# Shift passes of an attention score loop on two 32-row tiles of one half of the rows

## The chip, the cores and the metric

The kernel runs on one core of one Trainium2 chip. The metric is the time of one execution on the device in microseconds, the median of several runs. A kernel is compared with the one before it on the same chip.

## The reference

Two layers on an input of 2 batches of 512 tokens with 128 features: cross-attention with 16 heads of 64, then a mixture of 8 experts of which each token takes two.

```python
def _L0_xattn_ref(x, latents, ...):          # x: context (2,154,128); latents: tokens (2,512,128)
    x = layer_norm(x, ln_m_g, ln_m_b)
    lat = layer_norm(latents, ln_l_g, ln_l_b)
    q = lat @ Wq
    kv = jnp.concatenate([x, lat], axis=1) @ Wkv
    k, v = jnp.split(kv, 2, axis=-1)
    ...
    dots = jnp.einsum('bhid,bhjd->bhij', q, k) * scale
    attn = jax.nn.softmax(dots, axis=-1)
    out = jnp.einsum('bhij,bhjd->bhid', attn, v)
    ...
    return out @ Wout

x = x + _L0_xattn_ref(ctx_1024, _layernorm(x), ...)
x = x + _L0_ffn_ref(_layernorm(x), ...)      # gate, softmax, top 2 of 8, relu(x W1 + b1) W2 + b2
```

All of it is fp32. A query sees 512 + 154 = 666 keys, and its softmax takes the largest score off first.

## The kernel before

**Steps and tiles.** Attention runs in 16 steps; a step is one pair of heads in one batch. The two heads of a pair lie on the two halves of the 128 rows (partitions): head 0 on rows 0 to 63, head 1 on rows 64 to 127. The 666 keys are six key tiles (`KT`) of 111 (`KP`). Scores are computed transposed, keys by queries, into the accumulator `sc` with two buffers (`kt % 2`) and a bank of 512 queries for each head.

**TensorE's order in a step** is written out by hand, and each engine's own code likewise; engines meet at semaphores alone. For each key tile, `dots` (line 379) issues three pairs of matmuls (line 395), products of the high and low parts of keys and queries. The first waits until the exponential of the tile two before has been read out of the same buffer (`exp_done`). Then come the two matmuls of line 401, called the **shift** here: they add the negative maximum of each query to the scores. `max_row` holds it spread over 64 rows for each head, with zeros in all but 4, and a matmul with `ones_r` sums these rows and so lays the maximum on all 111 keys. The last one raises `shifted`, on which ScalarE's `exponent` (line 681) waits.

After each key tile of step s comes a unit of the **lead** (`lead_next`, line 356): scores of step s + 1 from the high parts alone, two matmuls of 444 columns (units 0 to 3) or four of 222 (units 4 and 5), into `mx` or `xo` by turns. VectorE reduces each to partial maxima (`reduce_max`, line 837), and a unit waits until the reduction two before is done (`max_done`). Step 0 runs its first key tile ahead of the first unit; step 15 has no lead.

**The maxima.** `join_max` (line 851) joins the partial maxima into `neg_max`, of 2 x 64 columns with 4 in use for each head. TensorE turns it (`turn_max`, line 372), and VectorE's `spread_max` (line 856) multiplies the turned 128 columns with the selection `sel`, so that row 64 h + t of `max_row` holds the maxima of query tile t of head h and zeros elsewhere. GpSimd builds `sel` at the start (lines 1066 to 1070).

**The rest of a step** on TensorE: the projections for step s + 2 (lines 321 to 323, on all 128 rows), `turn_max`, the weighted sums `pv` (line 415, 111 rows and 64 columns on each half of the columns), and in between the sum of the exponentials (`total`). GpSimd adds up exponentials meanwhile, VectorE splits high and low parts and takes reciprocals. Behind step 15 come the output projection and the experts (`hidden`, `expert_out`).

Of the kernel before, what the change touches and what calls it, by code (L numbers as in the profile page):

```python
# [15 lines left out]
F32 = mybir.dt.float32  # L16
F32R = mybir.dt.float32r
# [5 lines left out]
P = 128  # L23
# [16 lines left out]
SCALE = HD ** -0.5  # L40

UNITS = 6
TURN = 64
RING = 11
QKB = 2
VH = KT // 2
# [34 lines left out]
def xattn_moe(nc, x, ctx_in, g_m, b_m, g_l, b_l, wq, wkv, wout, wg, w1, b1, w2, b2, out):  # L81
    with ExitStack() as stack:
# [14 lines left out]
        ident = sb("ident", [P, P])  # L97
        ident_r = sb("ident_r", [P, P], F32R)
        sel = sb("sel", [P, QT])
        sel2 = sb("sel2", [P, 2, QT])  # L100
        ones = sb("ones", [P, HD])
        ones_r = sb("ones_r", [P, KP], F32R)
# [17 lines left out]
        k_pair = sb("k_pair", [P, QKB, 2, J], F32R)  # L120
        v_sb = sb("v_sb", [P, 2, KT, 2 * P])
        part_max = sb("part_max", [P, 2, 2, QT])
        neg_max = sb("neg_max", [P, 2, TURN], F32R)
        max_row = sb("max_row", [P, 2, N], F32R)
        probs = sb("probs", [P, RING, 2, N])
        psum_acc = sb("psum_acc", [P, 2, 2, N])
# [192 lines left out]
        def _(pe):  # L319
# [52 lines left out]
            def turn_max(n, bank=sc[:, 1, 1, :]):  # L372
                pe.wait_ge(neg_ready, n + 1)
                if n == 0:
                    pe.wait_ge(ident_ready, 1)
                pe.matmul(bank[:, 0:P], neg_max[:, :, :].rearrange("p h c -> p (h c)"), ident_r[:, :],  # L376
                          start=True, stop=True).then_inc(neg_turned, 1)

            def dots(s, kt):
                if kt == 0:  # L380
                    later = min(s + 2, STEPS) if s >= 1 else 1
                    pe.wait_ge(q_lo_done, later)
                    pe.wait_ge(k_lo_done, 2 * later)
                e = s * KT + kt
                if e >= 2:
                    pe.wait_ge(exp_done, e - 1)
                if kt == 1 and s >= 1:
                    pe.wait_ge(row_done, s + 1)
                    if s == 2:
                        pe.wait_ge(kv_ready, 4)  # L390
                at = slice(kt * KP, (kt + 1) * KP)
                for k_part, q_part in ((0, 0), (0, 1), (1, 0)):
                    for h in range(2):
                        r = slice(h * HD, (h + 1) * HD)
                        pe.matmul(sc[0:KP, kt % 2, h, :], k_pair[r, s % QKB, k_part, at],  # L395
                                  q_pair[r, s % QKB, q_part, :], start=(k_part + q_part == 0), stop=False)
                if kt == 0:
                    pe.wait_ge(row_done, s + 1)
                for h in range(2):
                    r = slice(h * HD, (h + 1) * HD)  # L400
                    mm = pe.matmul(sc[0:KP, kt % 2, h, :], ones_r[r, :], max_row[r, s % 2, :],  # L401
                                   start=False, stop=True)
                mm.then_inc(shifted, 1)
# [108 lines left out]
            for s in range(STEPS - 1):  # L512
                made = s + 2 < STEPS
                ahead = 0 if s else 1
                for kt in range(ahead):
                    dots(s, kt)
                for kt in range(ahead, KT):
                    dots(s, kt)
                    lead_next(s + 1, kt - ahead)
                if ahead:  # L520
                    lead_next(s + 1, KT - 1)
                if made:
                    pe.wait_ge(exp_done, s * KT + KT - 1)
                    if batch_of(s + 2) == 0:
                        pe.wait_ge(wqk_split, pair_of(s + 2))
                    elif s == 2:
                        pe.wait_ge(kv_lo_pool, 3)
                    project_q(s + 2)
                    project_k(s + 2, 0, sc[:, 0, 1, :])
                    pe.wait_ge(exp_done, s * KT + KT)  # L530
                    project_k(s + 2, 1, sc[:, 1, 0, :])
                else:
                    pe.wait_ge(tail_loaded, 16 * 4)
                    pe.wait_ge(max_done, (s + 2) * UNITS - 1)
                    out_project(0, x1_ps[0], range(PAIRS))
                if v_half(s):
                    if v_weights(v_half(s)[0]) > 0:
                        pe.wait_ge(wv_split, v_weights(v_half(s)[0]))
                    pe.wait_ge(max_done, (s + 2) * UNITS - 1)
                    project_v(*v_half(s))  # L540
                pe.wait_ge(exp_done, s * KT + KT)
                if s == 1:
                    pe.wait_ge(max_done, (s + 2) * UNITS)
                    for n in range(QT):
                        mm = turn_inputs(1, n, pj[:, n * P:(n + 1) * P])
                    mm.then_inc(norm_turned, 1)
                    for n in range(QT, QT + CT):
                        at = P + (n - QT) * CP
                        mm = turn_inputs(1, n, sc[:, 1, 1, at:at + CP])
                    mm.then_inc(norm_turned, 1)  # L550
                turn_max(s + 1)
                if s > HALVED:
                    total(s - 1)
                for kt in range(KT):
                    if kt == SUM_AT and 1 <= s <= HALVED:
                        if s == 1:
                            pe.wait_ge(kv_ready, 3)
                        total(s - 1)
                    pv(s, kt)
# [66 lines left out]
            s = STEPS - 1  # L626
            for kt in range(KT):
                dots(s, kt)
            pe.wait_ge(sum_copied, s - 1)
            total(s - 1)  # L630
            for kt in range(3):
# [171 lines left out]
        def _(dve):  # L803
# [46 lines left out]

            def join_max(n):
                dve.wait_ge(max_done, UNITS * (n + 1))
                dve.tensor_reduce(neg_max[:, :, 0:QT], part_max[:, :, :, :].rearrange("p a h t -> p h t a"),
                                  AX.X, ALU.min).then_inc(neg_ready, 1)

            def spread_max(n, bank=sc[:, 1, 1, :]):
                dve.wait_ge(neg_turned, n + 1)
# [19 lines left out]
                dve.reciprocal(at, at).then_inc(recip_done, 1)  # L877

            chained(dve.memset(moments[:, :, :, :], 1.0))
            dve.memset(neg_max[:, :, :].bitcast(F32), 0.0)  # L880

            def input_tiles(b):
                return [(t, x_tok[:, b, t, :]) for t in range(QT)] + \
# [41 lines left out]
                variance(1, 0, QT)  # L925
                variance(1, QT, QT + CT)

            dve.wait_ge(sel_ready, 1)
            spread_max(0, mx[:, 0, :])
            k_low(1, 1, mx[:, 1, :])  # L930
            q_low(1, pj)
# [121 lines left out]
        def _(pool):  # L1053
            pool.memset(ident[:, :], 0.0).then_inc(setup_p, 1)
            pool.memset(earlier[:, :, :], 1.0).then_inc(setup_p, 1)
            pool.memset(half_power[:, :], -0.5).then_inc(setup_p, 1)
            pool.memset(sel2[:, :, :], 0.0).then_inc(setup_p, 1)
            pool.memset(ones[:, :], 1.0).then_inc(ones_ready, 1)
            pool.memset(ones_h[:, :], 1.0).then_inc(ones_ready, 1)
            pool.memset(ones_r[:, :].bitcast(F32), 1.0).then_inc(ones_ready, 1)  # L1060
# [2 lines left out]
                               base=0, pattern=[[-1, P]], channel_multiplier=1).then_inc(consts, 1)  # L1063
            pool.affine_select(out=earlier[:, :, :], in_=earlier[:, :, :], compare_op=ALU.is_ge, fill=0.0,
                               base=-1, pattern=[[1, E], [-1, E]], channel_multiplier=0).then_inc(consts, 1)
            pool.affine_select(out=sel2[:, :, :], in_=sel2[:, :, :], compare_op=ALU.not_equal, fill=1.0,
                               base=0, pattern=[[-TURN, 2], [-1, QT]], channel_multiplier=1).then_inc(consts, 1)

            pool.wait_ge(consts, 3)
            pool.tensor_tensor(sel[:, :], sel2[:, 0, :], sel2[:, 1, :], ALU.add).then_inc(sel_ready, 1)  # L1070
            pool.tensor_copy(ident_r[:, :], ident[:, :]).then_inc(ident_ready, 1)

# [143 lines left out]
```

## Time and profile before

| | us |
|---|---|
| median of 3 runs | 345.45 (345.3 to 345.55) |
| the profiled execution | 345.02 |
| its span in the trace | 343.3 |
| TensorE busy (matmuls) | 336.5 |
| VectorE busy | 271.0 |
| GpSimd busy | 253.9 |
| ScalarE busy | 193.6 |

The busy time of a matmul group is a union, so two matmuls that run on two halves of the rows count once, and it tells how long some matmul was under way, not whether the next could have started sooner. What a pass costs is therefore read from starts: how long after one pass the next one begins. A row of the timeline merges neighbours of one line; its start is that of the first, and a narrow window shows a pass alone.

### The profile page before, as it was taken

Reading aid. Unit: us, or ns where it says so; the run is one execution under the profiler, and the core shown is the slowest. Engines: PE = TensorE matmul, PEld = TensorE weight load, DVE = VectorE, ACT = ScalarE, POOL = GpSimd, SP = SyncE. Lnnn points to the kernel's source line nnn. Section 1 sums busy time; section 2 is a strip of 40 time slices with the busy share of each in tenths; the row PEclk is TensorE's granted clock in tenths of the full one; section 3 lists DMA queues with packets and bytes.
Section 4 is the critical chain, followed back from the end, with each engine's and each line's share of the span. In section 5 each row is a group of like instructions: output and inputs, shape, how many; then the busy total and the mean of one; then the engine's idle time right before and its main releaser. Section 6 shows DMA issues by size and latency. Waiting matters only on the chain.

```text
span 343.3 us, 6128 instructions
## 1 busy us (share of the span) xinstructions
PE 336.5 (98%) x2351; PEld 231.3 (67%) x2351; DVE 271.0 (79%) x430; ACT 193.6 (56%) x257; POOL 253.9 (74%) x163
## 2 busy tenths in 40 slices
PE   7899999999999999999999999999999999999996
PEld 6675657574757566575747565665684478999896
DVE  5989757988999999999879797979728998267333
ACT  2464768484947567584849485665803544045341
POOL 5639999999999999999999899989884772110000
PEclk9999999999999999999999999999999999999999
DMA  4730000000010000000000000000000000000000
GB/s 127 212 97 2 0 0 4 0 17 0 2 31 17 15 2 0 3 1 2 0 17 2 1 0 17 0 2 0 2 3 0 1 32 1 2 0 2 31 3 31
DMA packets 6713, 5.81 MB, mean 17 GB/s; under 512 B 743, under 2 KB 5789, under 8 KB 6685
## 3 DMA queue, kind: packets, MB, share of 16 engines
q1 hardware_dynamic: 6389, 5.29, 5.0%
q8 instruction: 19, 0.31, 0.4%
q10 hardware_dynamic: 296, 0.13, 0.1%
q14 instruction: 9, 0.07, 0.1%
HBM read 4.89 MB, written 0.52 MB: 16 GB/s over the span
## 4 chain that ended last, share of the span: by engine, by line
PE 94%; DVE 2%; ACT 1%; DMA 1%; issue 0%; POOL 0%; DVEq 0%
PE xo L415 25%; PE sc L395 21%; PE mx L619 8%; PE sc L401 6%; PE sc L321 6%; PE sc L323 5%; PE sc L322 5%; PE mx L352 3%; PE xo L352 3%; PE mx L506 2%; PE xo L506 2%; PE xo L424 2%; PE mx L322 1%; PE mx L321 1%; PE mx L323 1%; PE xo L430 1%
## 5 line engine op out<-in xcount | busy, mean ns | idle before, releaser
L1144 POOL TENSOR_TENSOR psum_acc<-psum_acc,probs 111x1024 f32<-111x1024 f32 x63 | 161.4, 2561 | 9.3 <-DVE psum_acc L866 1.9
L688 ACT ACTIVATE probs<-sc 111x1024 f32<-111x1024 f32 x96 | 98.2, 1027 | 18.9 <-PE sc L401 11.4
L415 PE MATMUL xo<-probs,v_sb 111*64 111x512 f32 x384 | 88.2, 596 | 0.0
L395 PE MATMUL sc<-q_pair,k_pair 64*111 64x512 f32 x576 | 85.9, 401 | 0.8 <-ACT v_sb L678 0.4
L395 PEld LDWEIGHTS sc<-q_pair,k_pair 64*111 64x111 f32 x576 | 44.6, 171 | 29.1 <-issue 12.2
L415 PEld LDWEIGHTS xo<-probs,v_sb 111*64 111x64 f32 x384 | 26.2, 137 | 42.3 <-issue 38.7
L877 DVE RECIPROCAL recips<-recips 128x128 f32<-128x128 f32 x64 | 54.0, 904 | 0.0
L843 DVE TENSOR_REDUCE part_max<-mx 128x2 f32<-128x888 f32 x32 | 34.6, 1081 | 18.0 <-PE mx L352 16.6
L1144 POOL TENSOR_TENSOR psum_acc<-probs 111x1024 f32<-111x1024 f32 x16 | 38.4, 2398 | 8.0 <-ACT probs L688 8.0
L704 ACT COPY recips<-xo 128x512 f32<-128x512 f32 x16 | 9.4, 585 | 56.8 <-PE xo L424 48.8
L401 PE MATMUL sc<-max_row,ones_r 64*111 64x512 f32 x192 | 38.2, 390 | 0.0
L779 ACT ACTIVATE probs<-sc,cols 128x512 f32<-128x512 f32 x32 | 21.5, 686 | 28.3 <-PE sc L323 28.0
L843 DVE TENSOR_REDUCE part_max<-xo 128x2 f32<-128x888 f32 x30 | 32.5, 1084 | 1.8 <-PE xo L352 0.3
L1023 DVE SCALAR_TENSOR_TENSOR x_tok<-mx,score,x_tok 128x128 f32<-128x128 f32 x62 | 17.3, 340 | 20.5 <-PE mx L619 20.3
L619 PEld LDWEIGHTS mx<-w_sb,probs 128*128 128x128 f32 x248 | 29.9, 191 | 2.0 <-issue 0.8
L1151 POOL TENSOR_TENSOR o_t<-o_t,recips 128x512 f32<-128x512 f32 x16 | 20.6, 1290 | 13.5 <-DVE recips L877 13.5
L619 PE MATMUL mx<-w_sb,probs 128*128 128x128 f32 x248 | 30.2, 275 | 0.0
L871 DVE TENSOR_TENSOR acc_lo<-psum_acc,acc_hi 111x1024 f16<-111x1024 f32 x13 | 24.9, 1919 | 1.2 <-ACT acc_hi L698 1.2
L401 PEld LDWEIGHTS sc<-max_row,ones_r 64*111 64x111 f32 x192 | 17.1, 170 | 5.2
L352 PE MATMUL mx<-k_pair,q_pair 64*128 64x444 f32 (+1 forms) x128 | 18.2, 318 | 0.6 <-ACT k_pair L673 0.5
L847 DVE TENSOR_REDUCE part_max<-mx 128x4 f32<-128x888 f32 x16 | 17.3, 1082 | 1.4
L858 DVE TENSOR_TENSOR max_row<-sc,sel 128x512 fp32r<-128x512 f32 x15 | 10.4, 691 | 9.7 <-PE sc L376 9.6
(179 smaller groups left out, 521.2 us busy)
## 6 DMA issues: line engine op xcount, KB each, us to landing
w_raw<-in_L_ffn_W SPq DMA_DIRECT2D x8, 128.0 KB, 2.4
x_tok<-in_x SPq DMA_DIRECT2D x2, 256.0 KB, 3.1
wv_raw<-in_L_xattn_Wkv SPq DMA_DIRECT2D x4, 128.0 KB, 3.4
wout_sb<-in_L_xattn_Wout SPq DMA_DIRECT2D x1, 512.0 KB
wqk_raw<-in_L_xattn_Wq SPq DMA_DIRECT2D x7, 64.0 KB, 2.0
wqk_raw<-in_L_xattn_Wkv SPq DMA_DIRECT2D x7, 64.0 KB, 2.1
out<-x_tok SPq DMA_DIRECT2D x1, 256.0 KB, 2.0
out<-x_tok SPq DMA_DIRECT2D x2, 128.0 KB, 1.7
```

The lines of the kernel that those rows point to most:

```text
L321: pe.matmul(out_ap, st_hi, mv_hi, start=True, stop=False)
L352: mm = pe.matmul(to, q_pair[r, n % QKB, 0, t * P:(t + 1) * P], k_pair[r, n % QKB, 0, k_cols(u >= QT)], start=True, stop=True)
L395: pe.matmul(sc[0:KP, kt % 2, h, :], k_pair[r, s % QKB, k_part, at], q_pair[r, s % QKB, q_part, :], start=(k_part + q_part == 0), stop=False)
L401: mm = pe.matmul(sc[0:KP, kt % 2, h, :], ones_r[r, :], max_row[r, s % 2, :], start=False, stop=True)
L415: mm = pe.matmul(o_ps[h * HD:(h + 1) * HD, :], v_sb[0:KP, s // 2 % 2, kt, at:at + HD], probs[0:KP, e % RING, h, :], start=(kt == 0), stop= ...
L619: mm = pe.matmul(y_ps(g, t)[:, t * P:(t + 1) * P], relu_ring[:, (g * HC + c) % FR, t * P:(t + 1) * P], w2_sb[:, e * HC + c, :], start=(c = ...
L688: act.activation(probs[0:KP, e % RING, :, :], sc[0:KP, kt % 2, :, :], ACT.Exp).then_inc(exp_done, 1)
L779: act.activation(relu_ring[:, n % FR, :], hid_ps[:, n % 4, :], ACT.Relu, bias=cols[:, n % (E * HC):n % (E * HC) + 1]).then_inc(relu_done, 1)
L843: dve.tensor_reduce(part_max[:, 0, :, u], banks[:, :, 0:KW], AX.X, ALU.max, negate=True) \
L871: dve.tensor_tensor(acc_lo[0:KP, :, :], psum_acc[0:KP, s % 2, :, :], acc_hi[0:KP, :, :], ALU.subtract).then_inc(acc_lo_done, 1)
L877: dve.reciprocal(at, at).then_inc(recip_done, 1)
L1144: pool.tensor_tensor(psum_acc[0:KP, s % 2, :, :], first, probs[0:KP, e % RING, :, :], ALU.add) \
```

## The change

The constant `TURN` goes from 64 to 32, and `neg_max` gets a second copy (`COPIES = 2`), so its 128 columns are four groups of 32: copy 0 for head 0 and head 1, copy 1 for head 0 and head 1. `join_max` writes both copies, with two reductions. Turned and spread, `max_row` then has the maxima of head h on rows 32 h (copy 0) and 64 + 32 h (copy 1). The selection is built with the four groups, with one more small sum on GpSimd.

The shift leaves `dots` and becomes a function of its own, with a side: its two matmuls, for head 0 and head 1, take 32 rows each of one half, rows 0 to 31 and 32 to 63 for side 0, rows 64 to 95 and 96 to 127 for side 1. In the loop even key tiles use side 1, between `dots` and the lead as before; odd key tiles use side 0, behind the lead. Step 0's first tile and all of step 15 use side 1.

```diff
-TURN = 64
+TURN = 32
+COPIES = 2
...
-        neg_max = sb("neg_max", [P, 2, TURN], F32R)
+        neg_max = sb("neg_max", [P, COPIES, 2, TURN], F32R)
...
+            def shift(s, kt, side):
+
                 if kt == 0:
                     pe.wait_ge(row_done, s + 1)
                 for h in range(2):
-                    r = slice(h * HD, (h + 1) * HD)
+                    r = slice(side * HD + h * TURN, side * HD + (h + 1) * TURN)
                     mm = pe.matmul(sc[0:KP, kt % 2, h, :], ones_r[r, :], max_row[r, s % 2, :],
                                    start=False, stop=True)
                 mm.then_inc(shifted, 1)
...
                 for kt in range(ahead):
                     dots(s, kt)
+                    shift(s, kt, 1)
                 for kt in range(ahead, KT):
                     dots(s, kt)
+                    if kt % 2 == 0:
+                        shift(s, kt, 1)
                     lead_next(s + 1, kt - ahead)
+                    if kt % 2:
+                        shift(s, kt, 0)
...
             for kt in range(KT):
                 dots(s, kt)
+                shift(s, kt, 1)
...
-                dve.tensor_reduce(neg_max[:, :, 0:QT], part_max[:, :, :, :].rearrange("p a h t -> p h t a"),
-                                  AX.X, ALU.min).then_inc(neg_ready, 1)
+                for d in range(COPIES):
+                    ins = dve.tensor_reduce(neg_max[:, d, :, 0:QT],
+                                            part_max[:, :, :, :].rearrange("p a h t -> p h t a"), AX.X, ALU.min)
+                ins.then_inc(neg_ready, 1)
...
-            pool.affine_select(out=sel2[:, :, :], in_=sel2[:, :, :], compare_op=ALU.not_equal, fill=1.0,
-                               base=0, pattern=[[-TURN, 2], [-1, QT]], channel_multiplier=1).then_inc(consts, 1)
+            pool.affine_select(out=sel4[:, :, :, :], in_=sel4[:, :, :, :], compare_op=ALU.not_equal, fill=1.0,
+                               base=0, pattern=[[-2 * TURN, COPIES], [-TURN, 2], [-1, QT]],
+                               channel_multiplier=1).then_inc(consts, 1)
 
             pool.wait_ge(consts, 3)
+            pool.tensor_tensor(sel2[:, :, :], sel4[:, 0], sel4[:, 1], ALU.add).then_inc(sel_ready, 1)
+            pool.wait_ge(sel_ready, 1)
             pool.tensor_tensor(sel[:, :], sel2[:, 0, :], sel2[:, 1, :], ALU.add).then_inc(sel_ready, 1)
```

TensorE, step 1, from the second key tile (odd) to the lead behind the third, before. `q_pair`, `k_pair` are the scores (line 395), `max_row`, `ones_r` the shift (401); the rows with `mx` or `xo` are the lead (352).

```order
L395 MATMUL sc<-q_pair,k_pair 111x512 [waits row_done,exp_done]
L395 MATMUL sc<-q_pair,k_pair 111x512 x5
L401 MATMUL sc<-max_row,ones_r 111x512 x2
L352 MATMUL xo<-k_pair,q_pair 128x444 [waits k_hi_done,o_copied]
L352 MATMUL xo<-k_pair,q_pair 128x444
L395 MATMUL sc<-q_pair,k_pair 111x512 [waits exp_done]
L395 MATMUL sc<-q_pair,k_pair 111x512 x5
L401 MATMUL sc<-max_row,ones_r 111x512 x2
L352 MATMUL mx<-k_pair,q_pair 128x444 [waits k_hi_done,max_done]
```

The same place in the changed kernel, where these lines are 397, 406 and 354:

```order
L397 MATMUL sc<-q_pair,k_pair 111x512 [waits row_done,exp_done]
L397 MATMUL sc<-q_pair,k_pair 111x512 x5
L354 MATMUL xo<-k_pair,q_pair 128x444 [waits k_hi_done,o_copied]
L354 MATMUL xo<-k_pair,q_pair 128x444
L406 MATMUL sc<-max_row,ones_r 111x512 x2
L397 MATMUL sc<-q_pair,k_pair 111x512 [waits exp_done]
L397 MATMUL sc<-q_pair,k_pair 111x512 x5
L406 MATMUL sc<-max_row,ones_r 111x512 x2
L354 MATMUL mx<-k_pair,q_pair 128x444 [waits k_hi_done,max_done]
```

The odd tile's shift has moved behind the lead and the lead's wait, and the next tile's scores follow it at once; the even tile's shift stands where it stood.

VectorE at the end of a step's maxima, before: the last reductions, the join (line 853), the low parts of queries and keys, the spreading (858).

```order
L847 TENSOR_REDUCE part_max<-xo 128x2x2 [waits mx_ready]
L853 TENSOR_REDUCE neg_max<-part_max 128x2x4 [waits max_done]
L827 SCALAR_TENSOR_TENSOR q_pair<-sc,q_pair 128x512 [waits q_hi_done]
L834 TENSOR_TENSOR k_pair<-sc,k_pair 128x444 [waits k_hi_done]
L858 TENSOR_TENSOR max_row<-sc,sel 128x512 [waits neg_turned]
```

And in the changed kernel:

```order
L858 TENSOR_REDUCE part_max<-xo 128x2x2 [waits mx_ready]
L865 TENSOR_REDUCE neg_max<-part_max 128x2x4 [waits max_done]
L865 TENSOR_REDUCE neg_max<-part_max 128x2x4
L838 SCALAR_TENSOR_TENSOR q_pair<-sc,q_pair 128x512 [waits q_hi_done]
L845 TENSOR_TENSOR k_pair<-sc,k_pair 128x444 [waits k_hi_done]
L871 TENSOR_TENSOR max_row<-sc,sel 128x512 [waits neg_turned]
```

A second join stands ahead of the low parts; the rest of the order is unchanged.

## Rows read from the trace of the kernel before

**Rows 1.** The page, parts 1 and 4: busy times, and the chain by engine.

```profile
PE 336.5 (98%) x2351; PEld 231.3 (67%) x2351; DVE 271.0 (79%) x430; ACT 193.6 (56%) x257; POOL 253.9 (74%) x163
...
PE 94%; DVE 2%; ACT 1%; DMA 1%; issue 0%; POOL 0%; DVEq 0%
```

**Rows 2.** Windows, one score loop: length; busy PE, PEld, DVE, ACT, POOL (instructions); clock; DMA.

```profile
83.37:90.46 7.09, 7.09 (x66) 5.51 (x64) 5.85 (x6) 5.83 (x7) 6.95 (x5) 1.00 0.01 2
```

**Rows 3.** Timeline of that loop, narrow windows, TensorE: start us, us, engine line, shapes.

```profile
84.15 0.40 PE L401 MATMUL sc<-max_row,ones_r 64*111 64x512 f32 x2
84.38 0.37 PE L352 MATMUL mx<-k_pair,q_pair 64*128 64x444 f32 x2
84.58 0.40 PE L395 MATMUL sc<-q_pair,k_pair 64*111 64x512 f32 x2
```

**Rows 4.** Timeline, the step's entry: weighted sums, then scores, with weight loads (PEld).

```profile
82.41 1.03 PE L415 MATMUL xo<-probs,v_sb 111*64 111x512 f32 x4
82.84 0.60 PE L415 MATMUL xo<-probs,v_sb 111*64 111x512 f32 x2
83.37 0.17 PEld L395 LDWEIGHTS sc<-q_pair,k_pair 64*111 64x111 f32 x2 [0.81 <-issue]
83.37 0.48 PE L395 MATMUL sc<-q_pair,k_pair 64*111 64x512 f32 x2
83.69 0.62 PE L395 MATMUL sc<-q_pair,k_pair 64*111 64x512 f32 x4
```

**Rows 5.** Timeline, the loop's exit: two short leads, then projections.

```profile
90.14 0.28 PE L352 MATMUL xo<-k_pair,q_pair 64*128 64x222 f32 x2
90.24 0.29 PE L352 MATMUL xo<-k_pair,q_pair 64*128 64x222 f32 x2
90.46 0.50 PE L321 MATMUL sc<-kv_hi,wqk_hi 128*128 128x512 f32 x1
90.80 0.39 PE L322 MATMUL sc<-kv_lo,wqk_hi 128*128 128x512 f32 x1
```

**Rows 6.** Timeline, an expert's output, the 8-row bias, the next expert.

```profile
288.65 0.39 PE L619 MATMUL mx<-w_sb,probs 128*128 128x128 f32 x2
288.76 0.28 PE L619 MATMUL mx<-w_sb,probs 128*128 128x128 f32 x1
288.97 1.15 PE L592 MATMUL xo<-b_sb,psum_acc 8*128 8x128 f32 x8
290.39 0.40 PE L322 MATMUL sc<-kv_lo,w_hi 128*128 128x512 f32 x1
```

**Rows 7.** Timeline, the scores' transposes to 8 columns, the next expert's second matmul.

```profile
285.25 0.60 PE L585 MATMUL xo<-ident,score 128*8 128x128 f32 x4
...
285.93 0.39 PE L322 MATMUL sc<-kv_lo,w_hi 128*128 128x512 f32 x1
```

**Rows 8.** Timeline of the loop: first and third exponential, weights of the third tile.

```profile
84.59 1.03 ACT L688 ACTIVATE probs<-sc 111x1024 f32<-111x1024 f32 x1 [0.51 <-PE sc L401]
85.67 0.27 PEld L395 LDWEIGHTS sc<-q_pair,k_pair 64*111 64x111 f32 x4 [0.19 <-ACT probs L688]
86.92 1.03 ACT L688 ACTIVATE probs<-sc 111x1024 f32<-111x1024 f32 x1 [0.17 <-PE sc L401]
```

**Rows 9.** Timeline of the last step's loop, TensorE.

```profile
263.47 0.41 PE L401 MATMUL sc<-max_row,ones_r 64*111 64x512 f32 x2
264.07 0.94 PE L395 MATMUL sc<-q_pair,k_pair 64*111 64x512 f32 x6 [0.19 <-ACT probs L688]
```

**Rows 10.** Timeline: VectorE behind the loop, and GpSimd at the start.

```profile
91.68 0.17 DVE L853 TENSOR_REDUCE neg_max<-part_max 128x8 fp32r<-128x16 f32 x1
92.10 0.69 DVE L827 SCALAR_TENSOR_TENSOR q_pair<-sc,q_pair 128x512 fp32r<-128x512 f32 x1 [0.24 <-ACT q_pair L669]
...
2.27 0.20 POOL L1070 TENSOR_TENSOR sel<-sel 128x4 f32<-128x4 f32 x1
5.03 1.03 POOL L1084 TENSOR_TENSOR rstd<-var_eps,half_power 128x4 f32<-128x4 f32 x1 [2.32 <-DVE var_eps L888]
```

More of the change, by code:

```diff
@@ L99, in xattn_moe @@
         sel = sb("sel", [P, QT])
+        sel4 = sb("sel4", [P, 2, 2, QT])
         sel2 = sb("sel2", [P, 2, QT])
@@ L375, in turn_max @@
                     pe.wait_ge(ident_ready, 1)
-                pe.matmul(bank[:, 0:P], neg_max[:, :, :].rearrange("p h c -> p (h c)"), ident_r[:, :],
+                pe.matmul(bank[:, 0:P], neg_max[:, :, :, :].rearrange("p d h c -> p (d h c)"), ident_r[:, :],
                           start=True, stop=True).then_inc(neg_turned, 1)
@@ L879, in _ @@
             chained(dve.memset(moments[:, :, :, :], 1.0))
-            dve.memset(neg_max[:, :, :].bitcast(F32), 0.0)
+            dve.memset(neg_max[:, :, :, :].bitcast(F32), 0.0)
             def input_tiles(b):
@@ L926, in second_moments @@
                 variance(1, QT, QT + CT)
-            dve.wait_ge(sel_ready, 1)
+            dve.wait_ge(sel_ready, 2)
             spread_max(0, mx[:, 0, :])
@@ L1056, in _ @@
             pool.memset(half_power[:, :], -0.5).then_inc(setup_p, 1)
-            pool.memset(sel2[:, :, :], 0.0).then_inc(setup_p, 1)
+            pool.memset(sel4[:, :, :, :], 0.0).then_inc(setup_p, 1)
             pool.memset(ones[:, :], 1.0).then_inc(ones_ready, 1)
```

## The prediction

> **What bounds the kernel now.** I read the page first: TensorE is busy 98% of the span, and it holds 94% of the chain of work that ended last [rows 1]. So a change to TensorE's stream is a change to the time, unless another engine is close behind. Then the windows of one step of attention. Its score loop (six key tiles) lasts 7.09 us, with TensorE busy throughout at a granted clock of 1.00; ScalarE and VectorE are each busy 5.8 of them [rows 2]. A busy TensorE may still be waiting inside, so I went to starts of passes in the timeline. A pass is a pair of matmuls, one on rows 0 to 63 and one on rows 64 to 127, that start together. A pass of 512 columns is followed by the next after 0.23 us (shift at 84.15, lead at 84.38), a lead of 444 columns after 0.20 [rows 3]. A whole key tile (three score passes, one shift, one lead) is therefore 4 x 0.23 + 0.20 = 1.12 us. Six of them, of which the last two have two short lead passes of 0.10 each [rows 5] in place of one, make 6.72 us. The rest of the 7.09 is 0.19 at the entry (next part) and about 0.15, rounding left aside, of waiting for exponentials: the weights of tile 2 wait 0.19 us for ScalarE, and in turn ScalarE's third exponential waits 0.17 us for a shift [rows 8]. TensorE and ScalarE thus hold each other in a ring with hardly any slack, through two score buffers.
>
> **What a change of tile shape costs.** This is the term that decides, and three places of the trace have it. At a step's entry the tiles go from 111 rows by 64 columns to 64 rows by 111 columns: the last weighted-sum pass starts at 82.84 and the first score pass at 83.37, 0.53 later, where such passes follow each other after 0.43 (82.41 to 82.84); the next one starts at 83.69, after 0.32 instead of 0.23 [rows 4]. That is 0.10 + 0.09 = 0.19 us. At the loop's exit the tiles go from 64 rows to 128: 0.22 instead of 0.10, then 0.34 instead of 0.23, together 0.23 us [rows 5]. The third place has a 32-row tile: the expert bias, with 8 rows. The experts' matmuls before it follow each other after 0.11 (288.65, 288.76), and the bias starts at 288.97, 0.21 after the last; from its first matmul to the second matmul of what follows are 1.42 us, where eight passes of 0.11 and one of 0.23 are 1.12 [rows 6]. Two changes cost 0.40 us, 0.20 each. What becomes late is the same each time: the weights, which otherwise load under the matmul before, start only when that one has run out, and the trace names no releaser but "issue" (0.81 us without a load at the entry) [rows 4]. Against it stands one place: the scores' transposes are narrower in columns (8) with all 128 rows, and there 0.68 us pass where four passes of 0.11 and one of 0.23 are 0.67 [rows 7]. So not every new size costs; each change in the number of rows in these rows does.
>
> The change makes each shift pass a pair of 32-row tiles between 64-row passes. No row shows 64 beside 32, so the price of a change lies between 0 and 0.23 (what could be gained lies in the overlap, the first rival). I take 0.19, the row in which 64-row score passes are what comes next, with the same weights of 111 columns.
>
> The Trainium skill, page "TensorEngine Tiling (Array Packing)", Tiling Modes, Key Properties, speaks against this change: it says that going to another tiling mode, and not only to another tile, drains TensorE, and it lists 64-row and 32-row tiles as two modes. By that rule the sum is the one below; without it, that of the first rival. Rows 4 to 6 agree with it for other pairs of modes; for this pair no row does or doesn't.
>
> **The sum.** Steps 1 to 14 have two changes of shape each today, at entry and exit. With the change every shift has one before and one after it; an even tile's lies between scores and lead, an odd tile's between lead and the next tile's scores, and the last one's exit takes the place of today's exit. That is 13 instead of 2, so 11 more. Step 0 also runs its first tile alone, and its last shift stands ahead of one more lead: 12 more. The last step has no leads, and its last shift went to another shape already: 11 more. 14 x 11 + 12 + 11 = 177, and 177 x 0.19 = 33.6 us. The passes themselves stay at 0.23 us: the 8-row matmuls ran at the pace of the 128-row ones [rows 6]. The overlap with the other half of the rows is then worth nothing, since the stream runs out on both sides of each shift.
>
> What it gives back are the waits for exponentials. Two tiles in the loop become 2 x 1.12 + 4 x 0.19 = 3.00 us of TensorE. Today's ring takes 2.33 us for two tiles (exponentials at 84.59 and 86.92 [rows 8]); for an odd tile the lead of 0.20 and one change of 0.19 now stand inside it, 2.72, still under 3.00. So no exponential is waited for, and the 0.15 us per step go: 15 x 0.15 = 2.3. In the last step TensorE waits twice: 263.47 to 264.07 is 0.60 where a pass is 0.23, with the pass behind it 0.09 late, and once more like it. That is 0.9 us [rows 9]. There two tiles become 2 x 0.92 + 4 x 0.19 = 2.60 against a ring of 2.33 + 0.19, so those waits go too. 33.6 - 2.3 - 0.9 = **+30.4 us**.
>
> Edits that cost nothing. The second copy of the negative maxima is one more reduction of 0.17 us on VectorE; behind it VectorE waits 0.24 us for ScalarE anyway [rows 10], and in TensorE's order the turn of the maxima stands behind all projections of the step. Were that cover gone, it would be 15 x 0.17 = 2.6 us at most. GpSimd has one more small sum at the start, next to one of 0.20 us, ahead of a wait of 2.32 us for VectorE [rows 10]. The spreading multiply on VectorE and the transpose keep their shapes. The shift of an odd tile is now queued behind the lead's wait for the maxima of two units before, and ScalarE's exponential waits for that shift; with 1.5 us a tile against a VectorE that is busy 5.85 us for six reductions [rows 2], that wait is over early. Nothing behind the loop is touched.
>
> The profiled execution took 345.02 us (span 343.3), 0.4 below the median of 345.45. With 30.4 more it is 375.4, and the median 375.8; I forecast **376 us**, with 360 to 383 as this case's own range: 0.10 per change (the gap alone, with the loads hidden) gives 177 x 0.10 - 3.2 = +14.5, 360; 0.23 gives +37.5, 383.
>
> **The rivals.** *First, tiles of 64 and 32 rows run side by side without a stop* (not slower). Then the two shift tiles take one half of the rows while the other half does its lead, and each half saves one pass of 0.23 in two tiles. For it speaks that the two halves are separate pairs already, and rows 7. But the ring gives that back. Tile 1's shift starts after 6 score passes and 2 leads, 1.78 us, where it was 7 passes and a lead, 1.81. From there the odd buffer's ring has the lead inside, 2.33 + 0.20 = 2.53 per two tiles, twice a step: tile 5's shift starts 0.40 - 0.03 later, and the loop ends right behind it instead of 0.21 later, with a lead. That is +0.16 per step, and the even tiles' waits of 0.15 go: about 0, **345.5 us**; between 342 (the odd ring doesn't bind; each step gets a pass of 0.23 back) and 348 (no wait goes). It decides if a change between 64 and 32 rows costs under about 0.014 us, 0.15 over a step's 11.
>
> On that the Trainium skill has a rule too: "TensorE: Matmul & The Clock Gate", Part 3, says that matmuls in tiles of other row groups run at the same time and that weights for another row group load under running matmuls. It doesn't say whether tiles of two sizes may do so, and no row shows it.
>
> *Second, only the half concerned stops.* Then the other half goes on under it, and what binds is the odd ring: 2.53 + 0.19 = 2.72 per two tiles against 2.33, two rings per step, 0.78, and 0.19 more ahead of tile 1's shift: about 15 x 0.95 = +14, **360 us**.
>
> *Third, the two 32-row tiles in one half run one after the other*, on top of the stops: 96 passes x 0.23 = +22, **398 us**. Against it: the pairs on two halves start together today.
>
> **How the numbers follow.** The stop on both sides has 0.70, since each change in the number of rows in rows 4 to 6 has one; side by side 0.18 (of it 0.05 faster, 0.07 within 0.2%, 0.06 slower); one half alone 0.08; one after the other 0.04. Faster or slower by 0.2%, 0.7 us, is about what a measurement of this kernel can tell from no change: faster 0.05, same 0.07, slower 0.88. The range: 360 to 383 and the second rival hold about 0.74; it reaches down to 346, into the first rival's upper half, and leaves 0.19 out.
>
> **What would show it.** Right: in the loop the first 32-row shift starts about 0.33 us after the last score pass instead of 0.23, and the pass behind the shift 0.3 or more after it, with "issue" ahead of the weight loads in place of ScalarE; the loop at about 9.0 us instead of 7.09; no wait of TensorE for exponentials; ScalarE and VectorE with more idle time at unchanged durations. Wrong: shift and lead start within a few hundredths of each other on an even tile. Then the loop stays near 7.1 us and the waits for ScalarE ahead of odd tiles grow. A loop of about 8 us with TensorE waiting for exponentials would be the second rival.

## The result, and the profile after

| | before | after |
|---|---|---|
| median, same chip, 4 runs each, us | 345.38 (344.88 to 345.55) | 375.77 (375.27 to 376.25) |
| the profiled execution, us | 345.02 | 375.44 |
| its span, us | 343.3 | 373.7 |

The ratio is 1.0882, with a 95% interval of 1.0862 to 1.0903: the changed kernel is 30.4 us slower. The forecast was 376, with a sum of +30.4; the span grew by 30.4.

The page of the changed kernel, parts 1 and 4, answers to [rows 1].

```profile
PE 367.4 (98%) x2351; PEld 226.9 (61%) x2351; DVE 273.4 (73%) x446; ACT 192.4 (51%) x257; POOL 254.4 (68%) x164
...
PE 95%; DVE 2%; DMA 1%; ACT 1%; issue 0%; SPq 0%; DVEq 0%
```

TensorE is still the bound, busy for 30.9 us more with the same 2351 matmuls. VectorE's work is longer by 2.4 us, GpSimd's by 0.5, and both have a smaller share of the span than before. So the extra time is inside TensorE's stream, and nothing was added to that stream in number. The busy share alone says nothing of a stall here: it reads 98% in both kernels.

Three rows of the page's part 5 show which groups changed (columns: line, engine, operation, tiles, shape, count, then busy us and mean ns of one, then the idle time before them and what ended it).

```profile
L699 ACT ACTIVATE probs<-sc 111x1024 f32<-111x1024 f32 x96 | 98.6, 1027 | 52.3 <-PE sc L406 49.4
...
L406 PE MATMUL sc<-max_row,ones_r 32*111 32x512 f32 x192 | 46.5, 480 | 0.0
...
L406 PEld LDWEIGHTS sc<-max_row,ones_r 32*111 32x111 f32 x192 | 16.4, 167 | 31.2 <-issue 29.1
```

The exponential lasts 1027 ns as before, but ScalarE now waits 49.4 us for shifts, where it was 11.4 (rows of waits, below). The shift's weight loads wait 29.1 us for nothing but "issue", where they waited 5.2 us for anything at all:

```profile
L401 PEld LDWEIGHTS sc<-max_row,ones_r 64*111 64x111 f32 x192 | 17.1, 170 | 5.2
```

That is the sign that the prediction named: weights that used to load under the matmul before now start when it has run out.

The same score loop as in [rows 2], as a window (length; busy PE, PEld, DVE, ACT, POOL with instructions; clock; DMA):

```profile
91.12:100.17 9.05, 9.05 (x66) 5.05 (x65) 6.17 (x7) 5.72 (x6) 6.89 (x4) 1.00 0.01 2
```

It lasts 9.05 us instead of 7.09, at the same granted clock of 1.00. Where in it, a timeline of TensorE in narrow windows tells (start us, us, line, shapes), over tile 0 (even) and tile 1 (odd); it answers to [rows 3].

```profile
91.68 0.39 PE L397 MATMUL sc<-q_pair,k_pair 64*111 64x512 f32 x2
92.00 0.48 PE L406 MATMUL sc<-max_row,ones_r 32*111 32x512 f32 x2
92.42 0.47 PE L354 MATMUL mx<-k_pair,q_pair 64*128 64x444 f32 x2
92.72 0.86 PE L397 MATMUL sc<-q_pair,k_pair 64*111 64x512 f32 x6
...
93.42 0.36 PE L354 MATMUL xo<-k_pair,q_pair 64*128 64x444 f32 x2
93.71 0.49 PE L406 MATMUL sc<-max_row,ones_r 32*111 32x512 f32 x2
94.13 0.72 PE L397 MATMUL sc<-q_pair,k_pair 64*111 64x512 f32 x4
...
94.45 0.63 PE L397 MATMUL sc<-q_pair,k_pair 64*111 64x512 f32 x4
```

Read the starts. Even tile: from the last score pass to the shift 0.32 us, from the shift to the lead 0.42, from the lead to the next scores 0.30. In the kernel before these are 0.23, 0.23 and 0.20 [rows 3], so a shift costs 0.09 + 0.19 + 0.10 = 0.38. Odd tile: lead to shift 0.29, shift to scores 0.42, the first score pass to the second 0.32, where 0.20, 0.23 and 0.23 would stand: 0.09 + 0.19 + 0.09 = 0.37. So a change of tile costs 0.19, on either side of the lead and in either half of the rows. All 96 shifts of the trace are alike: what follows one starts 0.41 to 0.42 us behind it, whatever it is; in the kernel before it was 0.23 to 0.24 for all but three. The two 32-row matmuls of a shift run together: the pair is over in 0.48 or 0.49 us, where one of them lasts 480 ns.

The weight loads of the same stretch (in brackets what they waited for):

```profile
92.00 0.17 PEld L406 LDWEIGHTS sc<-max_row,ones_r 32*111 32x111 f32 x2 [0.38 <-issue]
92.41 0.19 PEld L354 LDWEIGHTS mx<-k_pair,q_pair 64*128 64x128 f32 x2 [0.24 <-issue]
```

Both loads, into the 32-row tiles and out of them, start with their matmul instead of ahead of it.

Groups of waits in the changed kernel (engine, tile and line, what was waited for; us, times, longest):

```profile
ACT probs L699 <- PE sc L406: 49.4, 92, 1.2
...
PEld sc L406 <- issue: 29.1, 80, 0.4
...
PEld sc L397 <- issue: 20.0, 47, 0.8
...
PEld sc L397 <- ACT probs L699: 1.0, 4, 0.2
```

The same groups in the kernel before:

```profile
ACT probs L688 <- PE sc L401: 11.4, 31, 1.0
...
PEld sc L395 <- ACT probs L688: 8.4, 39, 0.6
```

Score weights waited 8.4 us in 39 places for an exponential before; 1.0 us in 4 places is left. The ring of TensorE and ScalarE is slack now.

The chain of waits gives the length of a step, from the start of one step's weighted sums to the next:

```profile
85.46 4.44 PE xo L420 x20
...
103.19 4.44 PE xo L420 x20
```

That is 17.73 us. In the kernel before it was 15.78:

```profile
77.71 4.44 PE xo L415 x20
...
93.49 4.44 PE xo L415 x20
```

The difference of 1.95 compares with 11 x 0.19 - 0.15 = 1.94 by the terms of the forecast.

### The profile page after: what moved, and what is told of

Same layout as the page of the kernel before. It is cut to its first block, busy times and chain, and to the rows that moved or that the text cites. A ratio compares the mean times of both kernels' runs of the same rounds, so it can differ in the third digit from the quotient of the medians.

```text
span 373.7 us, 6145 instructions
## 1 busy us (share of the span) xinstructions
PE 367.4 (98%) x2351; PEld 226.9 (61%) x2351; DVE 273.4 (73%) x446; ACT 192.4 (51%) x257; POOL 254.4 (68%) x164
## 4 chain that ended last, share of the span: by engine, by line
PE 95%; DVE 2%; DMA 1%; ACT 1%; issue 0%; SPq 0%; DVEq 0%
PE xo L420 23%; PE sc L397 21%; PE sc L406 11%; PE mx L629 7%; PE sc L323 5%; PE mx L354 5%; PE sc L325 4%; PE sc L324 4%; PE xo L354 3%; PE mx L511 2%; PE xo L511 2%; PE xo L429 2%; PE mx L324 1%; PE mx L325 1%; PE mx L323 1%; DMA ctx_tok<-in_ctx 1%
## 5 line engine op out<-in xcount | busy, mean ns | idle before, releaser
L1160 POOL TENSOR_TENSOR psum_acc<-psum_acc,probs 111x1024 f32<-111x1024 f32 x63 | 155.0, 2461 | 9.4 <-DVE psum_acc L879 1.6
L699 ACT ACTIVATE probs<-sc 111x1024 f32<-111x1024 f32 x96 | 98.6, 1027 | 52.3 <-PE sc L406 49.4
L397 PE MATMUL sc<-q_pair,k_pair 64*111 64x512 f32 x576 | 87.3, 407 | 0.3 <-ACT v_sb L689 0.3
L854 DVE TENSOR_REDUCE part_max<-mx 128x2 f32<-128x888 f32 x32 | 34.7, 1083 | 28.8 <-PE mx L354 28.7
L406 PE MATMUL sc<-max_row,ones_r 32*111 32x512 f32 x192 | 46.5, 480 | 0.0
L406 PEld LDWEIGHTS sc<-max_row,ones_r 32*111 32x111 f32 x192 | 16.4, 167 | 31.2 <-issue 29.1
L884 DVE TENSOR_TENSOR acc_lo<-psum_acc,acc_hi 111x1024 f16<-111x1024 f32 x13 | 32.1, 2472 | 1.2 <-ACT acc_hi L709 1.2
L354 PE MATMUL mx<-k_pair,q_pair 64*128 64x444 f32 (+1 forms) x128 | 22.4, 387 | 0.6 <-ACT k_pair L684 0.5
L354 PEld LDWEIGHTS mx<-k_pair,q_pair 64*128 64x128 f32 x128 | 10.9, 184 | 11.5 <-issue 10.5
```

The costliest lines, as they stand in the source:

```text
L354: mm = pe.matmul(to, q_pair[r, n % QKB, 0, t * P:(t + 1) * P], k_pair[r, n % QKB, 0, k_cols(u >= QT)], start=True, stop=True)
L699: act.activation(probs[0:KP, e % RING, :, :], sc[0:KP, kt % 2, :, :], ACT.Exp).then_inc(exp_done, 1)
L854: dve.tensor_reduce(part_max[:, 0, :, u], banks[:, :, 0:KW], AX.X, ALU.max, negate=True) \
L884: dve.tensor_tensor(acc_lo[0:KP, :, :], psum_acc[0:KP, s % 2, :, :], acc_hi[0:KP, :, :], ALU.subtract).then_inc(acc_lo_done, 1)
L1160: pool.tensor_tensor(psum_acc[0:KP, s % 2, :, :], first, probs[0:KP, e % RING, :, :], ALU.add) \
```

## The experiments

The theory: each change between 64-row and 32-row tiles stops TensorE's stream for 0.19 us, and nothing else in the change matters. Its rivals: the moved order, the second copy with its join, the choice of the half, or two tiles of one half running one after the other. The price stands for "cost of one change" below, worked out as (difference of medians + 3.2 us of waits given back, as the prediction has them) / number of changes; after: (30.4 + 3.2) / 177 = 0.190. The 3.2 is a term of the forecast and not a measurement; without it the same price is 0.172, and what the trace gives for it stands in the section on why the prediction was right.

**The order alone.** The kernel before, its 64-row shift of odd tiles put behind the lead. All changes of shape are as before.

```diff
+            def shift(s, kt):
...
                 for kt in range(ahead, KT):
                     dots(s, kt)
+                    if kt % 2 == 0:
+                        shift(s, kt)
                     lead_next(s + 1, kt - ahead)
+                    if kt % 2:
+                        shift(s, kt)
...
```

> The order without the 32-row tiles: the kernel before, with the shift of odd key tiles behind the lead, still one pass of two 64-row tiles. The theory that the time goes to stops at each change between 64 and 32 rows: no change of shape is added, so the order can cost only what the ring between exponentials and scores takes. The lead of 0.20 us then stands inside the odd buffer's ring, first ahead of tile 1's shift and again in the ring to tile 3: the last tile's scores start up to 0.40 us later in 14 steps, +5 to +6, near 351 us, with waits of TensorE for ScalarE ahead of odd tiles. The rival that the order is what costs the 30 us: 370 to 376. If the ring has more slack than I read: 345.4.

Measured: 350.61 us against 345.21, ratio 1.0157 (1.0133 to 1.018). The window of one loop:

```profile
84.64:92.11 7.47, 7.47 (x67) 5.36 (x65) 7.11 (x9) 5.57 (x6) 6.89 (x4) 1.00 0.01 2
```

ScalarE in that loop (neighbours merged; the second of each pair is an even tile's):

```profile
87.20 2.00 ACT L696 ACTIVATE probs<-sc 111x1024 f32<-111x1024 f32 x2 [0.31 <-PE sc L403]
89.70 1.96 ACT L696 ACTIVATE probs<-sc 111x1024 f32<-111x1024 f32 x2 [0.50 <-PE sc L403]
92.22 1.02 ACT L696 ACTIVATE probs<-sc 111x1024 f32<-111x1024 f32 x1 [0.55 <-PE sc L403]
```

Odd tiles' exponentials start 2.50 and 2.52 us apart, where the prediction worked out 2.33 + 0.20 = 2.53 for a ring that has the lead inside. TensorE's waits for exponentials rise from 8.4 us to 12.6. So the order by itself costs 0.38 us a step (7.47 against 7.09), 14 x 0.38 = 5.3 in all. In the changed kernel this price isn't paid: its waits for exponentials are down to 1.0 us, and the next run, which has the order of before, is no faster.

**The 32-row tiles in the order of before.** The changed kernel with every shift between scores and lead, on one half.

```diff
                     dots(s, kt)
-                    if kt % 2 == 0:
-                        shift(s, kt, 1)
+                    shift(s, kt, 1)
                     lead_next(s + 1, kt - ahead)
-                    if kt % 2:
-                        shift(s, kt, 0)
```

> The 32-row tiles without the new order: the changed kernel, with every shift between scores and lead as before, all on the upper half. The theory of stops: 12 changes of shape more in steps 0 to 14 and 11 in the last, 191 in all, at 0.19 us each 36.3, less 3.2 of waits: +33, 378.5 us, 2 to 3 above the changed kernel. The rival that the odd shift behind the lead costs much of it: clearly under 375, towards 350. With no overlap of halves to lose, a time above 380 would speak for the two tiles of one half running one after the other.

Measured: 380.61 us against 345.21, ratio 1.1022 (1.0999 to 1.1045). The order of before is dearer here by 4.8 us. Of these, 2.7 are one change more in each of 14 steps (191 in all, by 0.19). With the remaining 2 us the time passed the mark that I had set for "one after the other". They aren't that: this row of the groups by line shows one matmul at 479 ns, and the timeline shows the pair over in 0.48.

```profile
L406 PE MATMUL sc<-max_row,ones_r 32*111 32x512 f32 x192 | 46.4, 479 | 0.0
...
52.42 3.36 DVE L881 TENSOR_TENSOR acc_lo<-psum_acc,acc_hi 111x1024 f16<-111x1024 f32 x1 [1.25 <-ACT acc_hi L706]
...
55.94 0.41 PE L429 MATMUL xo<-acc_hi,ones_h 111*64 111x512 f16 x2 [1.34 <-DVE acc_lo L881]
...
58.22 0.48 PE L406 MATMUL sc<-max_row,ones_r 32*111 32x512 f32 x2
```

The rows in between, of step 1, show what the 2 us are for the most part: TensorE waits 1.34 us for VectorE's subtraction `acc_lo`, which lasts 3.36 us there. It happens once; the changed kernel has no such wait at this place. For the last 0.8 us I have no reason. (What lengthens the subtraction stands in the last section.) The price: (35.4 - 1.3 + 3.2) / 191 = 0.195.

**One tile in each half.** As the run before, but the shift takes rows 0 to 31 for head 0 and rows 96 to 127 for head 1.

```diff
-                    r = slice(side * HD + h * TURN, side * HD + (h + 1) * TURN)
+                    r = slice(h * (HD + TURN), h * (HD + TURN) + TURN)
```

> 32-row tiles, one in each half: every shift takes rows 0 to 31 for head 0 and rows 96 to 127 for head 1, between scores and lead as before. The theory that the number of rows alone makes the stop: the same 191 changes x 0.19 less 3.2, +33, 378.5 us, as the run with both tiles in the upper half. The rival that two tiles in one half are what stops the stream (each half still has one stream here, as before): 345.4 us.

Measured: 380.26 us against 345.22, ratio 1.1012 (1.0993 to 1.1031), with the same single wait of 1.34 us. Two tiles on one half or one on each half make no difference that this could tell (380.61 and 380.26, on two chips). So a half that keeps its 64-row tiles gains nothing: both wait. The rows of the changed kernel above say the same: the even tile's shift lies on rows 64 to 127 alone, and the first matmul of the lead behind it, which uses rows 0 to 63, still starts 0.42 us later (92.00, 92.42).

**The copies without the small tiles.** The changed kernel's two copies, second join, four groups and selection, but a 64-row shift in the order of before, whose `ones_g` has ones only in the 32 rows of its own head (set by eight small instructions of VectorE at the start).

```diff
...
-                    r = slice(side * HD + h * TURN, side * HD + (h + 1) * TURN)
-                    mm = pe.matmul(sc[0:KP, kt % 2, h, :], ones_r[r, :], max_row[r, s % 2, :],
+                    r = slice(h * HD, (h + 1) * HD)
+                    mm = pe.matmul(sc[0:KP, kt % 2, h, :], ones_g[r, h, :], max_row[r, s % 2, :],
...
```

> The two copies alone: four groups of 32 rows, the second join and the new selection as in the changed kernel, but each shift is a pass of two 64-row tiles in the order of before; each tile's ones stand only in the 32 rows of its own head. The theory of stops: nothing, 345.4 us within 0.3. The rival that the second join of 0.17 us has lost its cover: 15 x 0.17 = +2.6, 348 us.

Measured: 345.30 us against 345.21, ratio 1.0001 (0.9989 to 1.0014). VectorE behind the loop, in answer to [rows 10]:

```profile
91.98 0.25 DVE L862 TENSOR_REDUCE neg_max<-part_max 128x8 fp32r<-128x16 f32 x2
92.40 0.69 DVE L835 SCALAR_TENSOR_TENSOR q_pair<-sc,q_pair 128x512 fp32r<-128x512 f32 x1 [0.17 <-ACT q_pair L677]
```

Two joins take 0.25 us instead of 0.17, and the wait for ScalarE behind them shrinks from 0.24 to 0.17. Every edit of the change but the tile shape and the order is thereby shown to cost nothing, within half a microsecond either way.

**One shift in six.** The run before, with 32-row tiles for the first key tile of each step alone: 16 shifts, 32 changes.

```diff
                     r = slice(h * HD, (h + 1) * HD)
+                    if kt == 0:
+                        r = slice(side * HD + h * TURN, side * HD + (h + 1) * TURN)
```

> One key tile in six: as the run with the copies alone, but the first key tile's shift of each of the 16 steps takes two 32-row tiles of the upper half. The theory of stops at a fixed price for each change: 32 changes x 0.19 = 6.1 us, less up to 1 us of the wait for the first exponential that they cover: 350.5 to 351.5 us. If a stop cost only where shifts crowd (a price that grows with their number), under 348; if a stop also breaks the ring behind it, over 353.

Measured: 351.09 us against 345.21, ratio 1.0164 (1.014 to 1.0187): 5.9 / 32 = 0.184 a change, without any waits given back. (Read from starts, about 0.5 us of waits came back here; with it the price is 0.20.) Both shapes in one loop, tile 0 and tile 1:

```profile
86.39 0.48 PE L408 MATMUL sc<-max_row,ones_g 32*111 32x512 f32 x2
86.81 0.47 PE L354 MATMUL mx<-k_pair,q_pair 64*128 64x444 f32 x2
...
87.80 0.39 PE L408 MATMUL sc<-max_row,ones_g 64*111 64x512 f32 x2
88.03 0.36 PE L354 MATMUL xo<-k_pair,q_pair 64*128 64x444 f32 x2
```

The tensors and the place in the order are the same, only the rows that are read differ: shift to lead is 0.42 us with 32 rows and 0.23 with 64. The time grows with the number of shifts, and the price of one change is about the same for 32 of them as for 177 or 191.

**33 rows and 32 rows.** Two kernels that touch nothing of before but the rows which a shift reads. Only the first 4 rows of a head's 64 hold maxima, so the sums are the same. The edit of the first is shown; the second has 32 in place of 33.

```diff
-                    r = slice(h * HD, (h + 1) * HD)
+                    r = slice(h * HD, h * HD + 33)
```

> The kernel before, with each shift on the first 33 rows of its head's half instead of 64 (the other 31 hold zeros). The theory that the shape of the tile makes the stop, and 33 rows still take a 64-row tile: nothing, 345.3 us within 0.3. The theory that any other number of rows than the neighbours' makes it: 191 changes at 0.19 us less 3.2 and up to 1.5 us of a wait in step 1: 378.5 to 380.5 us.

> The same with 32 rows: one row less, nothing else. Both theories: 191 changes, 378.5 to 380.5 us as the runs with 32-row tiles in the order of before; the price per change again 0.19 to 0.20 us. If the second join, the copies or the selection had a part in those runs: less.

Measured: with 33 rows 345.68 us against 345.13, ratio 1.0015 (1.0004 to 1.0026); with 32 rows 380.35, ratio 1.1017 (1.0995 to 1.1039). With 33 rows, the group and the timeline are:

```profile
L401 PE MATMUL sc<-max_row,ones_r 33*111 33x512 f32 x192 | 38.0, 393 | 0.0
...
84.29 0.40 PE L401 MATMUL sc<-max_row,ones_r 33*111 33x512 f32 x2
84.52 0.37 PE L352 MATMUL mx<-k_pair,q_pair 64*128 64x444 f32 x2
```

And with 32:

```profile
L401 PE MATMUL sc<-max_row,ones_r 32*111 32x512 f32 x192 | 46.4, 480 | 0.0
...
84.04 0.49 PE L401 MATMUL sc<-max_row,ones_r 32*111 32x512 f32 x2
84.46 0.48 PE L352 MATMUL xo<-k_pair,q_pair 64*128 64x222 f32 x4
```

One row less turns 0.23 us from shift to lead into 0.42, and adds 34.7 us to the kernel (1.3 of them the single wait for `acc_lo`, which this kernel has too). So what stops the stream isn't a different number of rows but something that 33 shares with 64 and 32 doesn't; I read it as the size of the tile that the rows are rounded up to; only the step from 33 to 32 was tried. The 0.5 us that 33 rows seem to cost is near what the runs can tell, and I have no reason for it.

**The price where the kernel before already pays it.** The expert bias of [rows 6] has 8 rows between 128-row passes. Here it runs on 111 rows: `b2` is padded with rows of zeros, and the scores are read at the start of the larger tensor that they lie in.

```diff
...
-                    mm = pe.matmul(pj[:, t * P:(t + 1) * P], score_t[:, b, t * P:(t + 1) * P],
-                                   b2_sb[:, :], start=True, stop=True)
+                    mm = pe.matmul(pj[:, t * P:(t + 1) * P], psum_acc[0:KP, 0, b, t * P:(t + 1) * P],
+                                   b2_sb[0:KP, :], start=True, stop=True)
...
```

> The stop taken out where the kernel before has it: the experts' bias term, which has 8 rows, is computed on 111 rows (the other weights multiply rows of zeros), so its tiles have the shape of their neighbours. The theory of stops: four changes of shape go (two bias terms, in and out), 4 x 0.20 = 0.8 us, 344.6 us; in the trace 1.12 us from the first bias matmul to the second matmul of the next expert, where 1.42 were. If the price belongs to these matmuls and not to the change of rows: 345.4.

Measured: 344.62 us against 345.22, ratio 0.9983 (0.9974 to 0.9993), the one version that beats both kernels. The timeline, in answer to [rows 6]:

```profile
288.96 0.28 PE L620 MATMUL mx<-w_sb,probs 128*128 128x128 f32 x1
...
289.07 1.06 PE L593 MATMUL xo<-b_sb,psum_acc 111*128 111x128 f32 x8
289.89 0.48 PE L322 MATMUL sc<-kv_hi,w_hi 128*128 128x512 f32 x1
290.20 0.39 PE L323 MATMUL sc<-kv_lo,w_hi 128*128 128x512 f32 x1
```

From the first bias matmul to the second matmul of what follows are 1.13 us, where it was 1.42. The prediction put eight passes of 0.11 and one of 0.23, 1.12 without a stop, beside the 1.42, so that part of its price is shown by taking it away. The rest lies ahead of the first bias matmul, which now starts 0.11 us behind the last one before it (288.96, 289.07), where it was 0.21. Together 0.39 us have gone for two changes, 0.20 each. There are two bias terms, so the clock time gives 0.6 / 4 = 0.15 a change, with an interval of about 0.06 to 0.22.

This also answers a rival that no run was made for, that a matmul on few rows is slow by itself: the eight 8-row matmuls in a row are over in 1.15 us [rows 6], the eight 111-row ones in 1.06. The difference is one late start, not eight. For 32-row matmuls of 512 columns no run has several in a row.

| kernel | changes of tile more than before | price of one, us |
|---|---|---|
| after | 177 | 0.190 |
| order of before, one half | 191 | 0.195 |
| order of before, one tile in each half | 191 | 0.193 |
| before, 32 rows | 191 | 0.194 |
| first key tile alone | 32 | 0.184 |
| bias on 111 rows | -4 | 0.15 |

(The three kernels with 191 changes all have the single wait of 1.3 us, which is taken off.)

## Why the prediction was right

- **The price of a change.** 0.19 us was taken from the step's entry [rows 4], of a range of 0 to 0.23; measured are 0.184 to 0.195 in the five kernels that have 32 or more changes. Its parts came out too: the matmul behind the change starts 0.09 to 0.10 late, and the next one as well.
- **The count.** 11 more in a step, 177 in all. The step grew by 1.95 us against 1.94 forecast, and the order with one more change a step is slower.
- **What it gives back.** The waits for exponentials fell from 8.4 us to 1.0, as argued from 3.00 us of TensorE for two tiles against a ring of 2.72. Those are waits of weight loads, and only a part of them makes a matmul late. In the starts of all passes of the score loops, those that have no change of tile before them come late by 3.2 us in all in the kernel before and by 0.3 in the changed one. So 2.9 us came back where 3.2 were forecast, and the price of a change is (30.4 + 2.9) / 177 = 0.188. The parts are less well sized: about 0.10 us a step where 0.15 was taken, made up by 0.6 in step 0. The order alone shows that the ring was sized rightly (2.50 to 2.52 against 2.53), and that the move costs 5.4 us where the ring binds. In the changed kernel TensorE with its stops takes longer for two tiles than the ring does, so that price is covered and the move even saves a change a step.
- **The free edits.** The second join and the selection cost nothing that the run with the copies alone could tell (345.30 us against 345.21); the wait of 0.24 us for ScalarE that was named as cover is what shrank.
- **The rivals.** Tiles of 64 and 32 rows don't run side by side without a stop: 0.42 us from shift to lead. A half doesn't stop alone: the lead's matmul on the half without a shift waits too, one tile in each half costs the same as two in one, and the loop is 9.05 us, not 8. Two tiles of one half don't run one after the other: the pair ends 0.48 us after its start.

What was off, though the total wasn't. First, the wording of the rule. The prediction spoke of "each change in the number of rows"; 33 rows between 64 and 111 beside 128 have no such price, so the number of rows isn't what counts. The size of the tile that the rows take fits all of these, and [rows 4 to 6] too, if a tile holds 32, 64 or 128 rows; of these sizes only the step from 32 to 33 was shown. Secondly, the exact agreement has some luck in it: TensorE's weight loads wait 2.6 us for `acc_lo` where it was 1.0, a term that the sum didn't have and that I haven't priced. With it goes a sign that didn't come out: VectorE's durations were to stay unchanged, and `acc_lo` went from 1919 to 2472 ns (rows in the last section). Thirdly, the expectations of the order of before (378.5) were 2 us short, for the wait in step 1, which is tied to where two engines meet and not to the tiles.

What stays open: what a shift on one half would save if the other half could go on. No kernel here had two 64-row shift passes in one half, and it wasn't tried.

## What to carry to other kernels

Read a matmul's cost from starts, and look for places where the tile shape changes: here each of them held the stream for 0.19 to 0.23 us, nearly or fully a pass of 512 columns (0.23), while the busy share stayed at 98%. A small matmul in a stream of larger tiles is cheapest in the larger tile, padded with zeros or ones that do nothing: 33 rows cost about nothing where 32 cost 35 us, and 111 rows in place of 8 gained 0.6 us. Weigh the passes that packing would save against two changes for each place where packed passes start and end: here every shift stood alone among 64-row passes and paid both. Whether several packed passes that stand together would gain was not tried.

## What the runs showed of the hardware that was not expected

**One row decides.** A matmul on 32 rows lasts 480 ns, the same one on 33 rows 393, and the neighbours move with it. The Trainium skill, "TensorEngine Tiling (Array Packing)", Tiling Modes, Key Properties, says that going to another mode drains TensorE; for 64 beside 32 rows this case's traces agree now, with 0.37 to 0.38 us for the way there and back.

**VectorE and GpSimd take turns.** VectorE's subtraction `acc_lo` reads two tensors, 13 times in all; the kernel before and the changed kernel:

```profile
L871 DVE TENSOR_TENSOR acc_lo<-psum_acc,acc_hi 111x1024 f16<-111x1024 f32 x13 | 24.9, 1919 | 1.2 <-ACT acc_hi L698 1.2
...
L884 DVE TENSOR_TENSOR acc_lo<-psum_acc,acc_hi 111x1024 f16<-111x1024 f32 x13 | 32.1, 2472 | 1.2 <-ACT acc_hi L709 1.2
```

The first of them lasts 1.38 us in the changed kernel and 3.36 in the order of before. GpSimd's sums around it show why. The changed kernel, VectorE and GpSimd:

```profile
50.09 2.39 POOL L1160 TENSOR_TENSOR psum_acc<-psum_acc,probs 111x1024 f32<-111x1024 f32 x1
52.18 1.38 DVE L884 TENSOR_TENSOR acc_lo<-psum_acc,acc_hi 111x1024 f16<-111x1024 f32 x1 [1.25 <-ACT acc_hi L709]
52.62 3.16 POOL L1160 TENSOR_TENSOR psum_acc<-psum_acc,probs 111x1024 f32<-111x1024 f32 x1
```

And GpSimd in the order of before, where VectorE's subtraction runs from 52.42 to 55.78:

```profile
52.31 2.35 POOL L1157 TENSOR_TENSOR psum_acc<-psum_acc,probs 111x1024 f32<-111x1024 f32 x1
54.62 2.32 POOL L1125 TENSOR_TENSOR kv_lo<-kv_t,kv_hi 128x512 fp32r<-128x512 f32 x1
```

In the first, a sum of GpSimd's ends at 52.48 and the subtraction 1.08 us after that; the sum begun meanwhile takes 3.16 us instead of 2.39. In the second the subtraction comes 0.11 us behind the start of a sum, which ends at 54.66, and the subtraction ends 1.12 us after that. So the subtraction's own part is 1.1 us both times, and the rest is what was left of GpSimd's instruction when it came: 0.3 us or 2.2. All 13 subtractions of the changed kernel last what is left of GpSimd's instruction and 1.08 us; in the kernel before nine do so within 0.02 us, and the four that find GpSimd idle take 1.21. The Trainium skill, "SBUF — State Buffer", SBUF: two separate sides, says that GpSimd and a VectorE instruction with two inputs from SBUF share a pair of ports under a lock that is held for a whole instruction; these rows agree. In the order of before the subtraction starts 0.24 us later than in the changed kernel (52.42, 52.18) and GpSimd's last sum of that step 0.31 us earlier (52.31, 52.62). So 0.55 us between two engines became a wait of 1.34 us on TensorE, in a kernel whose edit touched neither.
